# A post-norm block with attention: loading a pair's values in one piece and spreading them on GpSimd

### What does this kernel compute?

```python
# B = 4, L = 2048, E = 256, H = 16 heads, d = E // H = 16, K = 64
qkv = q @ in_proj_weight.T + in_proj_bias           # split into qh, kh, vh by head
qh = qh / math.sqrt(d)
scores = einsum('bhid,bhjd->bhij', qh, kh)
rel = clip(pos[None, :] - pos[:, None], -K, K) + K
bias = take_along_axis(einsum('bhid,rd->bhir', qh, rel_pe), rel, -1)
attn = softmax(scores + bias, axis=-1)
out = einsum('bhij,bhjd->bhid', attn, vh)           # the values are vh
```

### What does the change do?

The values of a pair are loaded into a new buffer `v_in` (two of them) with 16 x 17 contiguous numbers in each partition, where before the load itself wrote them into the padded buffers `v_head`. GpSimd copies them from `v_in` to `v_head`. The copy for pair s+1 is GpSimd's last work in its step s. The semaphore `v_spread` counts the copies; TensorE and the load of the pair after next wait on it.

```diff
+        v_in = [sb(f"v_in{j}", [P, NT, VW], F32) for j in range(2)]
...
             def load_values(s):
-                if s >= SLOTS:
-                    sp.wait_ge(av_done, NT * (s - SLOTS + 1))
-                if s < SLOTS:
-                    sp.wait_ge(values_zero, s + 1)
-                sp.dma_start(v_head[s % SLOTS][:, :, 0:VW], values[bass.ds(s, 1), :, :].rearrange(
-                    "s p (n w) -> (s p) n w", w=VW)).then_inc(v_loaded[s % SLOTS], 16)
+                if s >= 2:
+                    sp.wait_ge(v_spread, s - 1)
+                sp.dma_start(v_in[s % 2][:, :, :], values[bass.ds(s, 1), :, :].rearrange(
+                    "s p (n w) -> (s p) n w", w=VW)).then_inc(v_loaded[s % 2], 16)
...
+            def spread_values(s):
+                pool.wait_ge(values_zero, 3)
+                pool.wait_ge(v_loaded[s % 2], 16 * (s // 2 + 1))
+                if s >= 3:
+                    pool.wait_ge(av_done, NT * (s - 2))
+                pool.tensor_copy(v_head[s % 3][:, :, 0:VW], v_in[s % 2][:, :, :]).then_inc(v_spread, 1)
+
+            spread_values(0)
             for s in range(NH):
...
                 shift_tiles(s, buf, 12, NT - 1)
+                if has_pair(s + 1):
+                    spread_values(s + 1)
...
                 if n == 0:
-                    pe.wait_ge(values_zero, SLOTS)
-                    pe.wait_ge(v_loaded[r % SLOTS], 16 * (r // SLOTS + 1))
+                    pe.wait_ge(v_spread, r + 1)
                     if r > 0:
                         pe.wait_ge(acc_kept, r)
```

More of the change, by code:

```diff
@@ L73, in attention @@
         pe_st = sb("pe_st", [P, RB], F32R)
-        v_head = [sb(f"v_head{j}", [P, NT, 32], F32) for j in range(SLOTS)]
+        v_in = [sb(f"v_in{j}", [P, NT, VW], F32) for j in range(2)]
+        v_head = [sb(f"v_head{j}", [P, NT, 32], F32) for j in range(3)]
         bias_rows = sb("bias_rows", [P, NT, RB], F32)
@@ L97, in attention @@
         loaded2 = [sem(f"loaded2_{j}") for j in range(SLOTS)]
-        v_loaded = [sem(f"v_loaded{j}") for j in range(SLOTS)]
+        v_loaded = [sem(f"v_loaded{j}") for j in range(2)]
+        v_spread = sem("v_spread")
         half_a = sem("half_a")
@@ L232, in _ @@
             pool.memset(ident[:, :], 0.0).then_inc(const_done, 1)
-            for j in range(SLOTS):
+            for j in range(3):
                 pool.memset(v_head[j][:, :, :], 0.0).then_inc(values_zero, 1)
@@ L449, in weigh @@
                 for c in range(NC):
-                    last = pe.matmul(ps_acc[32 * c:32 * c + 32, :], v_head[r % SLOTS][:, n, :], probs[:, 4 * (n % 2) + c, :],
+                    last = pe.matmul(ps_acc[32 * c:32 * c + 32, :], v_head[r % 3][:, n, :], probs[:, 4 * (n % 2) + c, :],
                                      start=n == 0, stop=n == NT - 1)
```

### Where does the old version spend its time?

The page is one execution under the profiler, slowest core; times in us unless marked ns, Lnnn a source line. Parts: engine busy times, 40 slices in busy tenths (PEclk is TensorE's granted clock), DMA queues, the critical chain, the costliest instruction groups (busy, mean ns, idle before and its releaser), DMA issues. The chain is left out here.

```text
span 4415.9 us, 68543 instructions
## 1 busy us (share of the span) xinstructions
PE 3798.5 (86%) x25148; PEld 1935.7 (44%) x25148; DVE 2942.8 (67%) x4421; ACT 2758.0 (62%) x5420; POOL 800.4 (18%) x696
## 2 busy tenths in 40 slices
PE   7632999999999999999999999999999999562783
PEld 4311544444444444444444444444444444452552
DVE  3214777777777777777777777777777774467354
ACT  4320577777777777777777777777777777110352
POOL 0000111111111121111111111111111111232574
PEclk8865899999999999999999999999999999775897
DMA  6657566556555565665556666555565551550455
GB/s 200 213 189 155 127 153 164 133 131 134 129 128 128 130 149 127 138 136 130 127 126 142 137 138 132 133 129 126 134 143 137 132 129 37 201 199 1 108 139 136
DMA packets 549883, 604.82 MB, mean 137 GB/s; under 512 B 164192, under 2 KB 496576, under 8 KB 529088
## 3 DMA queue, kind: packets, MB, share of 16 engines
q1 hardware_dynamic: 515232, 559.76, 52.2%
q0 software_dynamic: 13312, 20.98, 2.6%
q10 hardware_dynamic: 21024, 19.93, 1.4%
HBM read 358.49 MB, written 245.21 MB: 137 GB/s over the span
## 5 line engine op out<-in xcount | busy, mean ns | idle before, releaser
L268 ACT ACTIVATE a_probs<-a_ps_ring 128x512 f32<-128x512 f32 x4096 | 2166.3, 600 | 762.8 <-PE a_ps_ring L399 615.0
L329 DVE TENSOR_REDUCE a_maxima<-a_ps_a 128x1 f32<-128x1024 f32 x1024 | 1254.1, 1225 | 778.4 <-PE a_ps_a L369 555.3
L335 DVE CUSTOM_DVE_ANT_1 a_s_win<-a_ps_b,a_bias_win 128x1024 f32<-128x1024 f32 x960 | 1173.7, 1223 | 57.7 <-PE a_ps_b L369 54.5
L450 PE MATMUL a_ps_acc<-a_probs,a_v_head 128*32 128x512 f32 x8192 | 1132.8, 626 | 0.0
L244 POOL TENSOR_TENSOR a_s_win<-a_s_win,a_neg_max 128x1024 f32<-128x1024 f32 (+2 forms) x320 | 487.7, 1545 | 2793.2 <-DVE a_neg_max L344 2793.2
L399 PE MATMUL a_ps_ring<-a_q_st,a_ka 64*128 64x512 f32 (+3 forms) x2304 | 864.4, 422 | 9.3 <-issue 1.9
L399 PE MATMUL a_ps_ring<-a_q_st,a_kb 64*128 64x512 f32 (+3 forms) x2048 | 735.7, 415 | 0.0
L369 PE MATMUL a_ps_a<-a_ka,a_q_st 64*128 64x512 f32 (+3 forms) x1664 | 612.4, 436 | 107.7 <-DVE a_maxima L329 107.4
L399 PEld LDWEIGHTS a_ps_ring<-a_q_st,a_kb 64*128 64x128 f32 x2048 | 348.1, 194 | 633.3 <-ACT a_bias_rows L275 251.5
L399 PEld LDWEIGHTS a_ps_ring<-a_q_st,a_ka 64*128 64x128 f32 x2304 | 418.4, 186 | 457.4 <-issue 237.7
L369 PE MATMUL a_ps_b<-a_kb,a_q_st 64*128 64x256 f32 (+3 forms) x1664 | 591.5, 370 | 0.8 <-DVE a_maxima L335 0.5
(11 more groups left out here) (209 smaller groups left out, 2914.5 us busy)
## 6 DMA issues: line engine op xcount, KB each, us to landing
between_skew<-a_bias_rows SPq DMA_DIRECT2D x256, 512.0 KB, 6.4
a_bias_win<-between_skew SPq DMA_DIRECT2D x128, 512.0 KB, 5.7
a_bias_win<-between_skew SPq DMA_DIRECT2D x128, 384.0 KB, 5.6
a_ka<-between_ka_parts SPq DMA_DIRECT2D x128, 272.0 KB
a_q_st<-between_q_parts SPq DMA_DIRECT2D x128, 256.0 KB
a_kb<-between_kb_parts SPq DMA_DIRECT2D x128, 256.0 KB
a_ka<-between_ka_parts SPq DMA_DIRECT2D x128, 136.0 KB
between_q_parts<-p_parts SPq DMA_DIRECT2D x32, 512.0 KB
```

The lines of the kernel that those rows point to most:

```text
L268: act.activation(probs[:, 4 * (n % 2) + c, :], ps_ring[unit % 3][:, :], ACT.Exp).then_inc(ring_used, 1)
L329: dve.tensor_reduce(maxima[buf][:, t, 0:1], ps_a[:, :], AX.X, ALU.max).then_inc(max_a, 1)
L335: dve.tensor_tensor_reduce(out=kept, in0=ps_b[:, :].rearrange("p (a w) -> p a w", a=2), in1=bias_win[:, 0:t + 2:t + 1, :], scale=1.0, scal ...
L450: last = pe.matmul(ps_acc[32 * c:32 * c + 32, :], v_head[r % SLOTS][:, n, :], probs[:, 4 * (n % 2) + c, :], start=n == 0, stop=n == NT - 1)
```

### How fast was the old version?

| | us |
|---|---|
| time, median of 3 runs | 4396.01 (4373.06 to 4399.52) |
| profiled execution: its time | 4417.61 |
| profiled execution: its span | 4415.9 |
| TensorE busy in the span | 3798.5 (86%) |
| VectorE busy | 2942.8 (67%) |
| ScalarE busy | 2758.0 (62%) |
| GpSimd busy | 800.4 (18%) |

### Faster or slower?

The kernel now needs 4.4% less time.

The changed kernel takes 4193.13 us (median of 3 runs, 4193.11 to 4196.78) against 4396.01 us before: a ratio of 0.9555, with a 95% interval from 0.9505 to 0.9606. The profiled execution took 4196.78 us where the one before took 4417.61 us, 220.8 us less. (Lines of the kernel have moved down by some ten: L339 is the maximum that was L329, L459 the product that was L450.)

The account below looks back on a forecast made before the run. It took TensorE as nearest its limit in attention, with a hole at each pair's start. Pairs falling from 50.8 to about 48 us save 2.9 us on some 62 pairs, 180 us: 4396 - 180 = 4216 us, range 4155 to 4310.

Parts of the forecast that it names:

- GpSimd's copy: On GpSimd, behind the pair's shifts: a 128x272 copy of about 1.3 us a pair, off the path.
- The hole at the start of a pair: At each pair's start VectorE waits for the window bias of tile 0: 191.3 us over 58 pairs, 3.3 us each.
- the pieces hold up the queue: In SyncE's queue: the load's 2,048 pieces of 68 bytes hold the next bias write 9.85 us.
- The rival reading: SyncE's load, rival from the experiments: dropping its av_done wait (151 us) helped; pieces put back give 4193 us; no chance given.
- The size of this step: In SyncE's queue: write follows the load within about 1 us, the bias read goes out some 9 us earlier.
- The floor of a pair: Attention part: sixteen undisturbed tiles take 47.6 us, with the small transpose of the shift about 48 us a pair.
- The pair of before: Attention part before the change: a pair takes 50.8 us, 1994.10 to 2044.93; 2.9 us to save.
- The forecast of the slow side: On GpSimd: copy waits for a late load or holds shifts, 1.3 us a pair, 4479 us; slower by over 1% 0.04.

### Why was the prediction right?

The main cause is the 2,048 pieces of 68 bytes in which the values were loaded, at their place in SyncE's queue. SyncE issues its transfers in order, and the write of the bias behind these pieces took 10.1 us to issue (median over the pairs), where behind the contiguous load it takes 0.6; behind that write stands the read of the window bias that VectorE needs at the start of the next pair. With the pieces alone put back into the changed kernel, it took 4381.48 us against 4385.3 us before; with the load made contiguous alone, without GpSimd's copy, 4189.59 us.

- The hole at the start of a pair, VectorE's wait for the bias, was named as what the change acts on. That was right: the wait fell from 222.1 to 47.4 us over the span, TensorE's matmuls waited 90.3 us less for VectorE, and TensorE's clock hardly falls any more (39 falls to 1.2 GHz between 600 and 3400 us before, one after; 0.96 and 1.00 of full speed in a steady stretch of 600 us). The clock was the greater half: it accounts for the 121.4 us that TensorE is less long busy. The prediction had it within its floor of a pair and did not size it.
- That the pieces hold up the queue was taken on trust, and holds. The rival reading, that the load's wait for the products of an earlier pair (`av_done`) held SyncE, is out: without that wait and with the pieces the kernel stayed slow, and with it and without the pieces it was fast. The store ahead of the load already waits, by way of ScalarE, for the same products.
- The size of this step was wrong. The read was to go out some 9 us earlier, the whole hold-up of 9.85 us. Measured against VectorE's last maximum of the preceding pair, it goes out 6.4 us earlier in the median of the pairs (0.7 us ahead of it before, 7.1 us after). The write behind the load is indeed issued in 0.6 us, but the two reads behind it now take 4.7 us to issue where they took 1.4. With the load taken out of SyncE's queue altogether they still took 4.3, so this rest is not the load's. The four stores of 17 rows ahead of it, which take 15 to 16 us to issue in both kernels, are the likely cause; no run isolates it. Also the read lands more slowly, 7.2 us (median of the 384 KB pieces) against 5.6. That the time came out well all the same is partly luck: the hole was only 3.3 us, so a smaller advance than forecast was enough. The remaining waits are 24.9 us in 600 to 3400 us and no longer stop TensorE much.
- The floor of a pair, 48 us from sixteen undisturbed tiles, was right: the changed kernel's pairs are 48.1 us apart ((3487.7 - 457.2) / 63, from the first and last of VectorE's final maxima). The pair of before was mis-sized: 50.8 us was read from one pair, and the mean is 51.5 ((3704.0 - 460.7) / 63). So a pair saves 3.4 us, not 2.9, and 63 of them 213 us of the profiled execution's 220.8, where 180 was predicted; between the medians of the runs the gain is 202.9 us.
- GpSimd's copy was priced at 1.3 us by its additions of nearly the same size and took 0.417 us, off the path as said. The forecast of the slow side, in which GpSimd holds up its shifts, did not come about: leaving the copy out gave 4189.59 us against 4193.13.

The load was not the only lever. With the pieces left in place and the four stores of 17 rows ahead of them split into 16 rows and 1, the kernel took 4194.86 us. The write then sat even longer behind the load (19.8 us in the median), but the whole train of transfers passed sooner: from the first store to the end of the reads' issue it took 25.6 us, where it took 30.5 before and 24.2 after the change (medians over the pairs). Either cut closes the hole, and both end at the same time, because then TensorE sets it (busy 596.7 of 600 us after the change, 597.4 with the stores split). What was not tried is both together.

### What carries over to other kernels?

A transfer's cost is not only its own landing: in an in-order queue, look for the issue that takes ten times its usual time, see what stands ahead of it, and ask whether anything behind it ends a wait on the busy engine. Count the passage of the whole train, from its first issue to the one that matters, since a hold-up taken from one place can come back at the next. Price the gain by the hole that it closes, 3.3 us here, and not by the hold-up that vanishes, 9.4 us (9.85 less 0.43), and take the hole's mean over many pairs, not one pair. Ask as well what the busy engine's clock loses behind the hole: here that was more than the engine's idle time, 121.4 us beside 90.3.

### What did the runs show that was not expected?

- Making the load contiguous hardly made it faster: the median from issue to landing went from 14.4 to 13.7 us, with 128 pieces in place of 2,048. Issued by GpSimd, the scattered load landed in 7.2 us, so what stands ahead of it in SyncE's queue may set that; no run took it apart.
- Four stores of 17 rows, 34 KB each, took 15 to 16 us to issue; as eight of 16 rows and 1 row they took 3.81. The Trainium skill's page "DMA: Bandwidth & Descriptors", in "Why a DMA increments its semaphore by 16 and not by 1", says that a transfer is dealt to the largest number of engines up to 16 that divides the slowest dimension of both its sides, which leaves a 17-row store on one engine and spreads one of 16 rows. The issue times agree with it; no run here shows the engines one by one.
- The same page of the Trainium skill, in "Issuing engines are not separate DMA queues", says that issuing from several engines only saves the time that it takes to initiate a transfer, usually small beside the transfer itself. Here it was not small: with the scattered load alone moved to GpSimd, the write that had taken 10.1 us to issue behind it took 2.6, and the kernel's time fell to a ratio of 0.9578. The page of that profile counts only 64 packets for each of these loads, so GpSimd may move them in another way.
- The DMA engines' mean share was 0.12 to 0.14 for 12 us, with the stores split, while the write behind the 2,048 pieces was not issued. What limits the pieces in that stretch is open.
- The view of waits can name a semaphore that had long come: with the stores split it books 1065.1 us of SyncE's time on ScalarE for the writes of the bias, yet in the pair shown the data was there before the write came up. The wait for `av_done`, 151.0 us, was another such entry: the store ahead of the load had already waited for the same products, and the runs show that it cost nothing.
